# Hub columns through layer 1 as small products, statistics with a power on GpSimd, and a new order on all engines

## What was changed

Seven things change together.
- The hub columns are gathered from h, not from the copied gemm1 product, and sent through layer 1 by themselves: small products with 18 columns for two samples (eight hubs and the row sum each). Bias, hub excess and the row-sum value are made for a pair of samples at a time, on VectorE.
- The fp32 products take the unscaled weights (a transposed copy of the adjacency), which needs no row scale; the scaled weights are used for the fp16 products alone, split by ScalarE and VectorE.
- The reciprocal standard deviation is a power of -0.5 on GpSimd; the square roots and the Newton steps go away.
- The first tile of x is loaded ahead of the adjacency.
- TensorE's column sums stand earlier among the gemm1 products.
- Copies of gemm1's product, splits and bias additions are spread anew over VectorE, ScalarE and GpSimd, samples 2 and 3 take their second half first.
- The ring's buffers go round strictly in turn.

Calls and statements that are taken out of the lists and functions below are not shown where new ones take their place.

```diff
+    H_F32 = ((0, 0), (0, 1), (1, 0), (1, 1))
+    G_F32 = ()
+    RAW = (0, 1)
+    ASIDE = (0, 1, 2, 3)
+    GROUPS = ((0, 1), (2, 3))
+    GROUP_OF = {n: z for z, group in enumerate(GROUPS) for n in group}
...
+        PE_ORDER = (('bias',), ('warm', 9), ('raw',), ('bound_row',),
+                    ('weights',), ('gemm1_k0', 0, 0), ('gemm1_k0', 0, 1), ('bound_all',),
+                    ('colsum', 0), ('gemm1_k1', 0, 0), ('colsum', 1), ('gemm1_k1', 0, 1),
+                    ('colsum', 2), ('gemm1_k0', 1, 0), ('colsum', 3), ('gemm1_k1', 1, 0),
+                    ('gemm1', 1, 1), ('gemm1', 2, 0), ('hubs', 0), ('gemm1', 2, 1),
+                    ('gemm1', 3, 0), ('gemm1_k0', 3, 1), ('hubs', 1), ('gemm1_k1', 3, 1),
+                    ('gemm2', 0, 0), ('flag',), ('gemm2', 0, 1), ('gemm2', 1, 0),
+                    ('gemm2', 1, 1), ('gemm2', 2, 0), ('gemm2', 2, 1), ('gemm2', 3, 0),
+                    ('gemm2', 3, 1))
+        WHOLE = [(step[0].split("_")[0],) + step[1:] for step in PE_ORDER
+                 if step[0] in ("gemm1_k0", "gemm1", "gemm2")]
...
         def gather(eng, columns, n):
 
-            for m in range(KT):
-                eng.wait_ge(s_aside[n][m], 1)
+            for k in range(KT):
+                eng.wait_ge(s_h[n][k], 1)
             for t, v in enumerate(columns):
-                ins = eng.tensor_copy(hub_p[:, n, :, t:t + 1], g_f32[:, n, :, bass.ds(v, 1)])
+                ins = eng.tensor_copy(hub_h[:, :, n, t:t + 1], h_f32[:, n, :, bass.ds(v, 1)])
             ins.then_inc(s_hubs[n], 1)
...
+            sp.dma_start(x_sb[:, 0, 0], x[0, 0:P, :]).then_inc(x_in[0][0], 16)
             sp.dma_start(adj_sb[:, :, :], adj.rearrange("(m p) s -> p m s", p=P)).then_inc(in_adj, 16)
-            for n in range(B):
-                load(n)
+            for n, k in TILES[1:]:
+                sp.dma_start(x_sb[:, n, k], x[n, k * P:(k + 1) * P, :]).then_inc(x_in[n][k], 16)
...
+            def norm(n, k):
+
+                pool.wait_ge(s_var[n][k], 1)
+                v = nrm[:, n, 0, k:k + 1]
+                link(pool.tensor_scalar(v, meanvar[:, n, k, 1:2], EPS, HS ** -2, ALU.add, ALU.mult))
+                link(pool.tensor_tensor(rstd[:, n, k:k + 1], v, power[:, :], ALU.pow))
+                pool.tensor_scalar(nmr[:, n, k:k + 1], meanvar[:, n, k, 0:1], rstd[:, n, k:k + 1], -1.0,
+                                   ALU.mult, ALU.mult).then_inc(s_norm[n][k], 1)
...
-            def hub_excess(n):
-
-                pool.wait_ge(s_bias1[n], 1)
-                for m in range(KT):
-                    ins = pool.tensor_scalar(gt[:, n, m], hub_p[:, n, m], sc1[:, m, 0:1], bq[:, n, m:m + 1],
-                                             ALU.mult, ALU.add)
-                link(ins)
...
+            def g_high(n, m):
+
+                pool.wait_ge(s_q8[GROUP_OF[n]], 1)
+                pool.wait_ge(s_g[n][m], 1)
+                pool.tensor_scalar(g_split[:, n, 0, m], g_f32[:, n, m], 1.0, q8_of(n, m), ALU.mult, ALU.add
+                                   ).then_inc(s_ghi[n][m], 1)
...
+            hubs = {}
+            norm(0, 0)
             bound()
+            norm(0, 1)
+            norm(1, 0)
+            norm(1, 1)
+            norm(2, 1)
+            norm(2, 0)
+            h_high(2, 1)
+            norm(3, 1)
+            norm(3, 0)
+            h_low(2, 1)
             scales()
+            h_low(2, 0)
+            hubs[1] = hub_registers(pool, 1)
+            hubs[0] = hub_registers(pool, 0)
             gather(pool, hubs[1], 1)
+            hubs[2] = hub_registers(pool, 2)
+            gather(pool, hubs[0], 0)
+            hubs[3] = hub_registers(pool, 3)
+            gather(pool, hubs[3], 3)
+            gather(pool, hubs[2], 2)
             hub_values(0)
             set_hubs(0, hubs[0])
             hub_values(1)
+            g_high(1, 1)
             set_hubs(1, hubs[1])
             hub_values(2)
             set_hubs(2, hubs[2])
             hub_values(3)
             set_hubs(3, hubs[3])
...
+            def raw_back():
+
+                act.wait_ge(s_raw_t, 1)
+                nc.scalar.activation(w_raw[:, :, :].rearrange("p k s -> p (k s)"), ps_ring[0][:, 0], ACT.Copy
+                                     ).then_inc(s_raw, 1)
...
+            def weights_high():
 
                 act.wait_ge(w_transposed, 1)
+                nc.scalar.activation(w_t[:, 0].rearrange("p k s -> p (k s)"), ps_ring[2][:, 1], ACT.Copy
+                                     ).then_inc(s_whi, 1)
...
+            raw_back()
             weights_scaled()
             h_tile(0, 0)
+            weights_high()
+            add_bias2(0, 0)
             h_tile(0, 1)
             h_tile(1, 0)
             h_tile(1, 1)
+            h_tile(2, 1)
+            add_bias2(1, 0)
             h_tile(2, 0)
+            h_tile(3, 1)
             h_tile(3, 0)
+            h_high(2, 0)
             colsum_back()
+            add_bias2(0, 1)
+            add_bias2(2, 1)
             h_high(3, 0)
+            add_bias2(1, 1)
             h_high(3, 1)
+            add_bias2(3, 1)
+            set_aside(2, 0)
             g_tile(0, 0)
             g_tile(0, 1)
+            g_high(0, 0)
+            g_high(0, 1)
+            g_tile(1, 1)
             g_tile(1, 0)
+            g_high(1, 0)
             set_aside(3, 0)
             set_aside(3, 1)
             g_tile(2, 0)
             g_tile(2, 1)
+            g_high(2, 1)
             g_high(2, 0)
+            g_tile(3, 1)
             g_tile(3, 0)
             g_high(3, 1)
+            add_bias2(2, 0)
+            add_bias2(3, 0)
...
+            def weights_low():
+
+                dve.wait_ge(s_whi, 1)
+                V.tensor_tensor(w_t[:, 1].rearrange("p k s -> p (k s)"), ps_ring[2][:, 1],
+                                w_t[:, 0].rearrange("p k s -> p (k s)"), ALU.subtract).then_inc(w_ready, 1)
...
+            def h_low(n, k):
+
+                dve.wait_ge(s_hhi[n][k], 1)
+                V.tensor_tensor(h_split[:, n, 1, k], h_f32[:, n, k], h_split[:, n, 0, k],
+                                ALU.subtract).then_inc(s_hlo[n][k], 1)
+
+            def set_aside(n, m):
+
+                dve.wait_ge(s_gemm1, GEMM1_ORDER.index((n, m)) + 1)
+                V.tensor_copy(g_f32[:, n, m], unit("gemm1", n, m)[:, :, :].rearrange("p a n -> p (a n)")
+                              ).then_inc(s_aside[n][m], 1)
...
+            def bias1(z):
+
+                ns = samples(z)
                 dve.wait_ge(s_scales, 1)
+                dve.wait_ge(s_hub[z], 1)
+                c.link(V.tensor_reduce(hub_sum[:, :, ns], ps_hub[:, :, ns, 0:T], AX.X, ALU.add))
                 for m in range(KT):
...
+            def hub_rows(z):
+
+                ns, count = samples(z), len(GROUPS[z])
+                for m in range(KT):
+                    c.mark(V.tensor_scalar(hub_g[:, m, ns, T], ps_hub[:, m, ns, T], sc_raw[:, 1:2], b1q[:, m:m + 1],
+                                           ALU.mult, ALU.add))
+                dve.wait_ge(s_bias1[z], KT)
+                for m in range(KT):
+                    c.mark(V.scalar_tensor_tensor(
+                        hub_g[:, m, ns, 0:T], ps_hub[:, m, ns, 0:T], sc_raw[:, 0:1],
+                        bq[:, m, ns].rearrange("p (n o) -> p n o", o=1).to_broadcast([P, count, T]),
+                        ALU.mult, ALU.add))
+                c.reach()
+                V.tensor_scalar(hub_g[:, :, ns], hub_g[:, :, ns], 0.0, None, ALU.max).then_inc(s_q8[z], 1)
+
+            def hub_excess(z):
+
+                ns = samples(z)
+                dve.wait_ge(s_q8[z], 1)
+                c.link(V.tensor_reduce(excess[:, :, ns], hub_g[:, :, ns, 0:T], AX.X, ALU.add))
+                V.tensor_tensor(d_sum[:, ns].rearrange("p n m -> p m n"), hub_g[:, :, ns, T], excess[:, :, ns],
+                                ALU.subtract).then_inc(s_excess[z], 1)
...
                                            ).then_inc(s_o[n][m], 1)
 
             identity()
             bias_copy()
+            bn_part(0, 0, 0)
+            bn_part(0, 0, 1)
+            bn_end(0, 0)
             row_scales()
+            bn_part(0, 1, 0)
+            bn_part(0, 1, 1)
+            bn_part(1, 0, 0)
+            bn_end(0, 1)
+            bn_part(1, 0, 1)
+            bn_part(1, 1, 0)
+            bn_end(1, 0)
+            bn_part(1, 1, 1)
             bound_largest()
             bound_power()
             bound_inverse()
+            bn_end(1, 1)
+            bn_part(2, 1, 0)
+            bn_part(2, 1, 1)
+            bn_end(2, 1)
+            bn_part(2, 0, 0)
+            bn_part(2, 0, 1)
+            bn_end(2, 0)
+            bn_part(3, 1, 0)
+            bn_part(3, 1, 1)
+            bn_part(3, 0, 0)
+            bn_end(3, 1)
+            bn_part(3, 0, 1)
+            bn_end(3, 0)
+            weights_low()
+            bound_copy()
+            set_aside(0, 0)
+            set_aside(0, 1)
+            rank_quarters()
+            rank_values()
+            rank_places()
```

(136 more changed lines are left out.)

237 lines of the change are left out of this document (70 added, 167 removed), and 6 rows, old and new, of the table PE_ORDER.

## The program it belongs to

```python
h = jnp.maximum(_layernorm(x, axis=-1), 0.0)          # x: (32, 256, 1024)
# _construct_adj(h, 8)
fv = x.mean(axis=1)
nf = fv / jnp.linalg.norm(fv, axis=1, keepdims=True)
sim = nf[:, :, None] * nf[:, None, :]
_, idx = jax.lax.top_k(sim, kk + 1)
idx = idx[..., 1:]
adj = zeros.at[b_ix, r_ix, idx].set(1.0); adj = max(adj, adj^T); diag = 1
# _gc, twice (relu between)
h = x @ W.T + b
return jnp.einsum('bij,bjh->bih', adj / deg, h)
# end
x = x + gnn(h, adj, b1, adj, b2)
```

## The kernel as it stood

| | |
|---|---|
| time, median of 3 runs (lowest to highest) | 89.28 us (88.92 to 89.48) |
| profiled execution: its own time as the page gives it, the span of the slowest core | 87.5 us |
| spans of the eight cores | 85.2 to 87.5 us |
| mean granted TensorE clock, the two dies | 0.936 and 0.938 |
| busy: TensorE, VectorE, ScalarE, GpSimd | 65.5, 54.6, 47.0, 46.3 us |
| chain that ended last: TensorE, GpSimd, VectorE, DMA | 32%, 30%, 12%, 7% |

### Its profile

How to read it: one execution, slowest core, us unless ns; L and a number is a source line. 1 busy time by engine, 2 the same in 40 slices (tenths; PEclk the granted TensorE clock), 3 DMA queues, 4 the chain that set the end, 5 groups by cost and what they waited for, 6 DMA issues and landing times.

```text
span 87.5 us, 1182 instructions; the slowest of 8 cores (85.2 to 87.5 us)
## 1 busy us (share of the span) xinstructions
PE 65.5 (75%) x290; PEld 31.5 (36%) x290; DVE 54.6 (62%) x157; ACT 47.0 (54%) x71; POOL 46.3 (53%) x139
## 2 busy tenths in 40 slices
PE   0396499999999999599509999409992199969800
PEld 0395493453434346244103344103340133324500
DVE  5656489969998008679889219802939078946610
ACT  2300752767779906990599999930999910000000
POOL 4030035049199900099888869877792788830000
PEclk9999999999999999999996699997599956999999
DMA  0969899700000000000000000050051405345560
GB/s 24 323 159 262 281 373 347 259 15 0 0 0 7 0 0 0 0 0 0 4 4 0 0 0 0 0 240 0 7 240 56 187 4 240 163 165 201 190 239 20
DMA packets 3026, 8.77 MB, mean 100 GB/s; under 512 B 324, under 2 KB 840, under 8 KB 3016
## 3 DMA queue, kind: packets, MB, share of 16 engines
q1 hardware_dynamic: 3008, 8.65, 29.5%
q10 hardware_dynamic: 8, 0.00, 0.0%
HBM read 4.46 MB, written 4.19 MB: 99 GB/s over the span
## 4 chain that ended last, share of the span: by engine, by line
PE 32%; POOL 30%; DVE 12%; issue 8%; DMA 7%; POOLq 2%; DVEq 2%; ACT 1%; SPq 1%; ACTq 0%
PE ps_ring L1034 18%; DMA x_sb<-x 7%; PE ps_ring L1058 6%; POOL gt L428 5%; PE ps_cs L1002 4%; POOL g_split L449 4%; POOL gt L423 3%; DVE hub_p L311 3%; POOL x_sb L456 3%; POOL gt L426 2%; POOL u L437 2%; POOL hub_p L311 2%; POOL d_sum L431 2%; PE ps_ring L1096 2%; POOL u_split L441 2%
## 5 line engine op out<-in xcount | busy, mean ns | idle before, releaser
L1058 PE MATMUL ps_ring<-g_split,w_t 128*128 128x512 f16 (+1 forms) x102 | 24.7, 406 | 7.6 <-POOL g_split L449 7.6
L1058 PEld LDWEIGHTS ps_ring<-g_split,w_t 128*128 128x128 f16 x102 | 10.5, 105 | 21.6 <-issue 13.5
L1034 PE MATMUL ps_ring<-h_f,w_t 128*128 128x512 f32 x32 | 16.1, 651 | 0.0
L824 DVE SCALAR_TENSOR_TENSOR h_f<-ps_ring,sc,x_sb 128x512 f32<-128x512 f32 (+1 forms) x17 | 11.6, 714 | 7.1 <-POOL x_sb L456 4.1
L1034 PE MATMUL ps_ring<-h_split,w_t 128*128 128x512 f16 x48 | 12.6, 421 | 4.1 <-ACT g_f L548 4.1
L563 ACT ACTIVATE g_f<-g_f,bq,sc 128x1024 f32<-128x1024 f32 x8 | 9.9, 1235 | 6.8 <-DVE bq L798 6.8
L416 POOL TENSOR_TENSOR h_split<-h_f,h_split 128x1024 f16<-128x1024 f32 x4 | 8.5, 2134 | 6.6 <-ACT h_split L536 6.5
L713 DVE BATCH_NORM_STATS2 stats<-x_sb 128x6 f32<-128x512 f32 x16 | 10.8, 679 | 1.5 <-DMA x_sb<-x 1.5
L530 ACT ACTIVATE h_f<-x_sb,nmr,rstd 128x1024 f32<-128x1024 f32 x8 | 9.9, 1236 | 0.8 <-DVE nmr L746 0.5
L815 DVE SCALAR_TENSOR_TENSOR g_split<-g_f,q,g_split 128x1024 f16<-128x1024 f32 x8 | 10.2, 1280 | 0.2
L1034 PEld LDWEIGHTS ps_ring<-h_f,w_t 128*128 128x128 f32 x32 | 6.4, 212 | 7.4 <-issue 7.4
(11 more groups left out here) (94 smaller groups left out, 73.3 us busy)
## 6 DMA issues: line engine op xcount, KB each, us to landing
x_sb<-x SPq DMA_DIRECT2D x8, 512.0 KB, 10.4
out<-h_f SPq DMA_DIRECT2D x6, 512.0 KB, 2.7
out<-h_f SPq DMA_DIRECT2D x3, 256.0 KB, 2.7
adj_sb<-adj SPq DMA_DIRECT2D x1, 256.0 KB, 2.8
out<-h_f SPq DMA_DIRECT2D x2, 128.0 KB, 3.1
bias_rows<-b ACTq DMA_DIRECT2D x2, 1.0 KB
```

The costliest lines, as they stand in the source:

```text
L824: V.scalar_tensor_tensor(result[:, n, m, cols], place(n, m, cols), sc2[:, m:m + 1], x_sb[:, n, m, cols], ALU.mult, ALU.add).then_inc(s_o[n ...
L1034: ins = MM(unit("gemm1", n, m)[:, hf], w[:, m * P:(m + 1) * P], src[:, hf * HALF:(hf + 1) * HALF], start=k == 0 and z == 0, stop=k == KT - ...
L1058: ins = MM(place(n, m, cols), w[:, m * P:(m + 1) * P], src[:, cols], start=z == 0, stop=z == len(terms) - 1)
```

## Forecast, written ahead of the run

TensorE bounds the first half, GpSimd's hub steps the second. Start 11.8, TensorE work 55.8 and waits 3 give 70.6 us; 4.7 and 1.8 us behind make 77.1, a better clock 76.5 us, range 72.5 to 81 us.

## Measured

Faster: a run takes 11.8% less time than it did.

The kernel after takes 78.72 us (median of 4 runs, 78.08 to 78.92), the one before 89.10 us beside it: a ratio of 0.8825, with a 95% interval of 0.878 to 0.887. Times are medians of all runs of a kernel; runs in which one die showed a lower clock, or that took over 1.5% longer than the kernel's fastest, are left out of every ratio to the kernel before, and of the run with the new hub columns alone a single reading (86.83 us) is then left. The profiled execution took 78.08 us, its slowest core has a span of 76.3 us.

What follows compares the result with a forecast made beforehand.

Steps and rivals of the forecast that it cites:

- The waits go: TensorE, layers 1 and 2: idle 3.23, 3.19, 3.54 and 0.84 us, together 10.8 us, would go; 3 us allowed for new waits.
- The slower work goes: TensorE, layer 2: two batches taking 7.03 us behind waits instead of 5.34 us; 3.4 us would be saved.
- TensorE's own work of 55.8 us does not change: TensorE, first to last product: 70.0 less 10.8 and 3.4 us hardly changes; small products replace row sums.
- The start, 1 us sooner: TensorE's first layer-1 product: about 1 us sooner than 12.79 us, entered as 11.8 us.
- Column sums end near 26 us and the bias of sample 0 comes near 36 us: Layer 1: sums moved ahead end near 26 us, not 32.89; bias near 36 us, not 42.44, for two samples.
- this wait for two gathers as a way to end slower: Each pair's bias waits for both gathers: 10.8 us return, plus 2 us from ScalarE, 91 us; slower by over 1%: 0.03.
- The sum: Whole kernel: 11.8 plus 55.8 plus 3 us, last product at 70.6 us; 77.1 us with the rest, then 76.5 us.
- tail: After TensorE's last product: stays at 4.7 us, plus 1.8 us that the time holds beyond the span.
- a better clock at the start: Kernel start: a little better clock lowers the forecast from 77.1 to 76.5 us.

## Looking back

### Why the prediction came out near, and where its steps failed

**The outcome and its main cause.** The kernel went from 89.10 to 78.72 us because the values that GpSimd writes over the eight hub columns of g are now in place, for all four samples, before TensorE asks for them in layer 2. Before, they came 27.1 us apart from the first sample to the last, and three of layer 2's four batches waited 7.6 us for them in all, with two of them 3.4 us slower behind the wait; after, 16.0 us apart, with no such wait on the slowest core and none over 0.39 us on the others. Layer 2 fell from 32.4 to 21.1 us, and everything ahead of it together gained nothing (start at 50.37 before, 50.94 us after).

No one part of the change carries this; three are needed at once. Undone singly in the new kernel, each gives back about half of the gain of 10.4 us or a little more (5.5 to 6.1 us by the ratios): the column sums at their old places 84.72 us, the gathers of samples 2 and 3 behind sample 0's columns 84.44 us, the old order of VectorE's splits and ScalarE's copies 84.70 us. With the gathers or the queues undone the loss is in layer 2. With the column sums undone it lies ahead of layer 2, which still takes 21.3 us and only starts 6.4 us later: the early sums are why the front of the kernel came out even. Added to the old kernel, the hub columns gathered from h with the hub excess (the sum of a sample's clipped hub values) on VectorE reach only 87.62 us, and the new queue order on top of them 85.43 us. The excess on VectorE by itself is slower, 91.5 us. Wherever one condition is missing, the wait only moves: to the ring of buffers that holds layer 1's products (4.54 us), to the first small product of hub columns (6.83 us), to sample 0's columns (6.93 us), or to those of sample 1 (3.19 us) or of samples 2 and 3 (2.54 and 1.68 us).

**Step by step.**

- *The waits go.* The prediction counted 10.8 us of TensorE's waits in layers 1 and 2 and left 3 us. The size held: 2.09 us are left, at the first small product, the one that takes the hub columns of samples 0 and 1 through layer 1. The reason that was given, that GpSimd's share of the work shrinks, was too short: with the excess off GpSimd and the hub columns from h, in the old order, TensorE still waited 4.54, 1.55 and 2.48 us. One wait of before, 0.91 us for the ring, was not counted:

```profile
36.10 6.65 PE L1034 MATMUL ps_ring<-h_split,w_t 128*128 128x512 f16 x30 [0.91 <-ACT g_f L548]
```

- *The slower work goes.* The prediction gave 3.4 us back for two batches of layer 2 that took 7.03 us each behind a wait (granted clock 0.76, so in part at the lower of its two levels) instead of 5.34 us (1.00, the higher level). In layer 2 this came: all of it took 21.1 us at a granted clock of 1.00. But 1.7 us went again in layer 1, where 30 products took 8.32 us right after the 2.09 us wait (granted clock 0.79), as on three other cores; on the remaining four they took 6.63 us behind the same wait.
- *TensorE's own work of 55.8 us does not change.* From 14.20 to 72.07 us there are 57.9 us, less 2.1 us of wait, again 55.8 us. The match is partly luck, as both figures hold more than plain work. The one of before holds the uncounted wait of 0.9 us, 1.7 us for 12 products that took 4.45 us behind the ring's wait (2.75 us after), and 1.3 us for the first eight products (5.04 us, the next eight 3.70 us). The one of after holds the 1.7 us just named and 1.8 us for the first eight products (5.51 us). Without these it is 51.9 us before and 52.3 us after.
- *The start, 1 us sooner: this step failed.* The first product was put at 11.8 us and came at 14.20 us on the slowest core, 1.4 us later than before; over the eight cores the median start went from 12.8 to 13.4 us. The change takes away ScalarE's early square root, and with it the early table load, which then stood ahead of the first copy of weights for 1.28 us. With a one-element copy at ScalarE's start the first product came at 13.33 us on the slowest core, with a median of 12.2 us, and the kernel took 76.87 us. The rest is seen in the rows, not tested: TensorE's first instruction waits until 4.83 us for the biases' transfer (it started at 3.60 us before), and the new kernel's chain runs through it. The Trainium skill (ScalarE: Activation LUTs, What ACT_TABLE_LOAD costs) puts the load at about 1,283 ns, and the trace agrees with 1.28 us. The further 1,380 ns that it counts for a drain at a switch of sets do not show at this first load: the next activation starts 0.02 us behind it.
- *Column sums end near 26 us and the bias of sample 0 comes near 36 us: this step failed.* The sums ended at 29.8 us (32.9 before); the late start makes 2.4 of the 3.8 us. The bias came at 41.6 us, hardly earlier than the 42.4 us of before. Behind the ranking of the nodes, which reads the column sums, GpSimd loads the hub indices of two samples into registers and gathers both, and only then comes the small product; the prediction named this wait for two gathers as a way to end slower, but gave it no time in its sum. VectorE and GpSimd after show it (index search, bias; gathers):

```profile
32.06 1.22 DVE L755 FIND_INDEX8 rank_idx<-hubs,fv 4x8 uint32<-4x1032 f32 x1
...
41.16 0.48 DVE L783 TENSOR_SCALAR bq<-hub_sum,sc_raw,b1p 128x2 f32<-128x2 f32 x2
```

```profile
35.65 1.05 POOL L307 COPY hub_h<-h_f 128x2 f32 x8 [5.08 <-issue]
37.48 4.02 POOL L307 COPY hub_h<-h_f 128x2 f32 x24 [0.78 <-issue]
```

From the end of the column sums to the bias it is 11.9 us after and 9.6 us before. So the early column sums do not bring the hub columns forward; they pay for a longer way to a bias that serves two samples. With the sums back at their old places the kernel lost 6.0 us.

**The sum.** 14.2 + 55.8 + 2.1 us make 72.1 us for the last product (forecast 70.6), and the 6.0 us behind it (6.5 forecast) make the 78.1 us of the profiled execution. The forecast of 76.5 us is 2.2 us under the median. The start is the term that was mis-sized, 2.4 us too early; waits (0.9 us) and tail (0.5 us) were put too long and hid a part of it. The last 0.6 us were taken off for a better clock at the start, and no row shows that gain: the first eight products took 4.64 to 6.69 us on the eight cores, against 3.61 to 5.14 us before.

**What stays open.** The ranking can only be early because h is: its last tile is written at 25.5 us after and 30.5 us before, by the statistics with the power on GpSimd and by copies taken off ScalarE's queue. That the old statistics would hold the column sums back is read from these rows; it was not run. The unscaled weights, the first tile of x ahead of the adjacency, the strict turn of the ring's buffers and the excess on VectorE were not undone in the new kernel either. Why the first eight products are slower than before stays open: the granted clock reads 1.00 there in both kernels.

### What to carry to other kernels

When several engines feed one in a loop per sample, shortening one member can give nothing, or less than nothing. Write down when each sample's input to the busy engine becomes ready, first and last, and compare it with when that engine asks for it: the first says how early the chain starts, the spread says what the loop costs. After taking out a warm-up instruction, look for what else it did: here it had loaded the table.

### What the runs showed of the hardware

Small operations on GpSimd stretch beside some of VectorE's. The same 128x2 subtraction before took 1.05 us beside a VectorE operation that reads two tiles from SBUF (it ran from 44.76 for 1.29 us), and 0.20 us beside one that reads a tile from PSUM and one from SBUF (two in a row from 55.09, 1.40 us together):

```profile
45.06 1.05 POOL L430 TENSOR_TENSOR d_sum<-q,gt 128x2 f32<-128x2 f32 x1
...
55.86 0.20 POOL L430 TENSOR_TENSOR d_sum<-q,gt 128x2 f32<-128x2 f32 x1
```

It also goes the other way: eight copies of hub columns took VectorE 3.95 us before, while GpSimd subtracted two tiles of 128x1024 (37.07 to 41.29 us), where GpSimd made eight such copies in 1.09 us right behind. One of VectorE's eight took 2.10 us, half of them 0.16 us or less. The Trainium skill (SBUF — State Buffer, Who interferes with whom) has the two engines share one pair of ports, which one instruction holds to its end while the other waits; both rows fit.

The power on GpSimd took 0.56 us for one value per partition. With the two operations beside it a tile's normalization takes 1.2 us there (7.24 to 8.46 us for the first tile).
